# A routed two-layer kernel on one core: expert numbers loaded one at a time, and the last four blocks finished without GpSimd

## What was changed

1. **Single expert numbers.** In stage 1, ScalarE and TensorE load one number per block with `value_load` (39 loads each) in place of three loads of 13. `value_load` also puts a bound check of the register behind the load. SyncE keeps its chunks.
2. **Last four blocks without GpSimd** (ALONE = 4). The roots of blocks 18 to 21 are made by ScalarE (Sqrt of `ve2` into `sd2`) and VectorE (reciprocal into `rs2`): once for blocks 18 to 20, once for 21. These four blocks are stored by SyncE (six samples) and ScalarE (ten). GpSimd's last store is that of block 16.
3. **Roots of the first pairs behind the last gather.** `power(0, 4)`, one instruction for blocks 0 to 7, stands behind all gathers; before, `power(0, 2)` and `power(2, 2)` stood among them. FINISH moves: pairs 0 to 3 are finished at blocks 12 and 13 (two pairs each), 4 to 7 at blocks 14 to 17, pair 8 behind block 18, pair 9 behind block 20.
4. **Six lower gathers ahead** (EARLY = 6 for 4).

```diff
-EARLY = 4
+ALONE = 4
+EARLY = 6
-FINISH = {7: (0,), 8: (1,), 10: (2,), 11: (3,), 12: (4,), 13: (5,), 15: (6,), 17: (7,), 19: (8,)}
+FINISH = {12: (0, 1), 13: (2, 3), 14: (4,), 15: (5,), 16: (6,), 17: (7,)}
...
             def out_of_block(j, samples):
...
+            for j in range(1, NB2 - ALONE, 2):
+                out_of_block(j, samples_of(j, SPT))
+            here = samples_of(NB2 - ALONE, SPT + SPT // 2)
+            out_of_block(NB2 - ALONE, here[0:SPT])
+            out_of_block(NB2 - ALONE + 1, here[SPT:])
...
@@ GpSimd
-                if i == 11:
-                    power(0, 2)
-                if i == 14:
-                    power(2, 2)
...
+            power(0, 4)
             rows_out(0)
+            power(4, 1)
             rows_out(2)
-            power(4, 1)
+            power(5, 1)
             rows_out(4)
+            power(6, 1)
             rows_out(6)
-            power(5, 1)
             rows_out(8)
-            for m in range(5, NB2 // 2 - 2):
+            power(7, 1)
+            rows_out(10)
+            for m in range(6, (NB2 - ALONE) // 2 - 2):
                 rows_out(2 * m)
-                power(m + 1, 1)
-            power_of(NB2 - 2)
-            rows_out(NB2 - 4)
-            power_of(NB2 - 1)
-            rows_out(NB2 - 2)
+                power(m + 2, 1)
+            rows_out(NB2 - ALONE - 4)
+            rows_out(NB2 - ALONE - 2)
@@ ScalarE, weights1
-                if b % CHUNK == 0:
-                    some[:] = registers(ON_ACT, bexi[0:1, b:min(b + CHUNK, NB1)], E - 1)
-                e = some[b % CHUNK]
+                e = act.value_load(bexi[0:1, b:b + 1], min_val=0, max_val=E - 1)
@@ ScalarE, behind the last gelu
+            act.wait_ge(ve2_ready, NB2 // 2)
+            act.activation(sd2[:, 0:3], ve2[:, NB2 - ALONE:NB2 - 1], ACT.Sqrt).then_inc(sd2_ready, 1)
+            half = SPT * (NB2 - ALONE + 1) + SPT // 2
+            samples = nc.values_load_multi_w_load_instructions(samp[0:1, half:SPT * NB2], (ON_ACT,))[1]
+            act.wait_ge(ve2_ready, NB2 // 2 + 1)
+            act.activation(sd2[:, 3:4], ve2[:, NB2 - 1:NB2], ACT.Sqrt).then_inc(sd2_ready, 1)
+            for k, sample in enumerate(samples, SPT // 2):
...
@@ TensorE, down
-                if b % CHUNK == 0:
-                    some[:] = registers(ON_PE, bexi[0:1, b:min(b + CHUNK, NB1)], E - 1)
-                e = some[b % CHUNK]
+                e = pe.value_load(bexi[0:1, b:b + 1], min_val=0, max_val=E - 1)
@@ VectorE
+                if j == NB2 - ALONE:
+                    finish(j // 2 - 1)
                 if j == NB2 - 2:
+                    dve.wait_ge(sd2_ready, 1)
+                    dve.reciprocal(rs2[:, NB2 - ALONE:NB2 - 1], sd2[:, 0:3]).then_inc(rs2_ready, 2)
                     finish(NB2 // 2 - 2)
             finish_of(NB2 - 2)
+            dve.wait_ge(sd2_ready, 2)
+            dve.reciprocal(rs2[:, NB2 - 1:NB2], sd2[:, 3:4]).then_inc(rs2_ready, 1)
             summed(NB2 - 1)
             finish_of(NB2 - 1)
```

More of the change, by code:

```diff
@@ L145, in cond_seq_kernel @@
         pidxi = sb("pidxi", [P, 1], I32)
-        mhalf = sb("mhalf", [P, 4])
+        mhalf = sb("mhalf", [P, 8])
         ringq = sb("ringq", [1, 2, RING])
@@ L267, in cond_seq_kernel @@
         ve2, rs2 = (sb(n, [P, NB2]) for n in ("ve2", "rs2"))
+        sd2 = sb("sd2", [P, 4])
         YF = 3 * NT + P
@@ L331, in cond_seq_kernel @@
          up_ps, hidA_sb, hidB_sb, down_ps, es_ready, x2_ready, xT2_ps, xT2_sb, up2_ps, hid2_sb, down2_ps,
-         ve2_ready, rs2_ready, yo_ready, x_half, b_stats, b_aggr, n_yg, n_sum, turned, half_stored) = map(sem, """
+         ve2_ready, rs2_ready, yo_ready, x_half, b_stats, b_aggr, n_yg, n_sum, turned, sd2_ready, half_stored) = map(sem, """
          ld_uv ld_ids ld_small ld_w2 ld_w1 ld_wo ld_rows consts act_own dve_own pool_own gs_zero gs_gram gram_ready
@@ L339, in cond_seq_kernel @@
          row_T_ps row_T_sb up_ps hidA_sb hidB_sb down_ps es_ready x2_ready xT2_ps
-         xT2_sb up2_ps hid2_sb down2_ps ve2_ready rs2_ready yo_ready x_half b_stats b_aggr n_yg n_sum turned half_stored""".split())
+         xT2_sb up2_ps hid2_sb down2_ps ve2_ready rs2_ready yo_ready x_half b_stats b_aggr n_yg n_sum turned sd2_ready half_stored""".split())
         hg_ready = [sem(f"hg_ready{i}") for i in range(RING)]
@@ L446, in _, with out_of_block, samples_of @@
             blocks(NB1, step1)
[L448 to L452, removed]
+            def out_of_block(j, samples):
+                sp.wait_ge(yo_ready, min(j // 2, NB2 // 2 - 1) + 1)
+                for q, sample in enumerate(samples):
                     sp.dma_start(out[bass.ds(sample, 1), :, :].rearrange("s t d -> (s t) d"),
                                  yo[q * T:(q + 1) * T, j, :], bounds_check="skip_entire_dma").then_inc(yo_stored, 16)
[L456 to L460, removed]
+            def samples_of(j, n):
+                return nc.values_load_multi_w_load_instructions(samp[0:1, SPT * j:SPT * j + n], (ON_SP,))[1]
+            for j in range(1, NB2 - ALONE, 2):
[3 more added lines that the diff above has]
+            out_of_block(NB2 - ALONE + 1, here[SPT:])
+            sp.wait_ge(yo_stored, 16 * (SPT * (NB2 - ALONE) // 2 + SPT + SPT // 2))
+            sp.wait_ge(half_stored, 16 * (SPT // 2 + 2 * SPT))
+            sp.wait_ge(last_stored, 16 * ((NB2 - ALONE) // 2))
         @block.gpsimd
@@ L658, in _ @@
                 gather_y(i, 1)
-                if i == 11:
-                    power(0, 2)
-                if i == 14:
-                    power(2, 2)
-            def power_of(j):
-                pool.wait_ge(ve2_ready, NB2 // 2 + j - (NB2 - 2))
-                pool.tensor_tensor(rs2[:, j:j + 1], ve2[:, j:j + 1], mhalf[:, 0:1], ALU.pow).then_inc(rs2_ready, 1)
+            power(0, 4)
             rows_out(0)
+            power(4, 1)
             rows_out(2)
-            power(4, 1)
+            power(5, 1)
             rows_out(4)
+            power(6, 1)
             rows_out(6)
-            power(5, 1)
             rows_out(8)
-            for m in range(5, NB2 // 2 - 2):
+            power(7, 1)
+            rows_out(10)
+            for m in range(6, (NB2 - ALONE) // 2 - 2):
                 rows_out(2 * m)
-                power(m + 1, 1)
-            power_of(NB2 - 2)
-            rows_out(NB2 - 4)
-            power_of(NB2 - 1)
-            rows_out(NB2 - 2)
+                power(m + 2, 1)
+            rows_out(NB2 - ALONE - 4)
+            rows_out(NB2 - ALONE - 2)
         @block.scalar
@@ L801, in _ @@
             act.wait_ge(cst2_ready, 1)
-            some = []
             def hidden(b, r):
@@ L873, in _ @@
                 hidden2(j + 1, (j + 1) % RING)
[L875 to L878, removed]
+            act.wait_ge(ve2_ready, NB2 // 2)
[5 more added lines that the diff above has]
+            for k, sample in enumerate(samples, SPT // 2):
+                j, q = NB2 - ALONE + 1 + k // SPT, k % SPT
+                if q == 0 or k == SPT // 2:
+                    act.wait_ge(yo_ready, j - (NB2 - ALONE + 1) + (NB2 - ALONE) // 2 + 1)
                 act.dma_start(out[bass.ds(sample, 1), :, :].rearrange("s t d -> (s t) d"),
-                              yo[q * T:(q + 1) * T, last, :], bounds_check="skip_entire_dma").then_inc(half_stored, 16)
+                              yo[q * T:(q + 1) * T, j, :], bounds_check="skip_entire_dma").then_inc(half_stored, 16)
         @block.tensor
```

## The computation

```python
# L0: gated low-rank response (Gram-Schmidt of U and V), residual
# L1: layer norm, token norm per sample, style scale and shift, then
probs = softmax(h_flat @ router_w); gates, idx = top_k(probs, 2)    # per token
hid = relu(einsum('nd,edf->nef', h_flat, exp_w1) + exp_b1)          # 8 experts, 128 -> 512
eout = einsum('nef,efd->ned', hid, exp_w2) + exp_b2                 # 512 -> 128
x = x + sum over the two chosen experts of gate * eout
# L2: one expert per SAMPLE (ids given)
h = gelu(einsum('bsh,bhi->bsi', x, Wi[e]) + bi[e])
o = einsum('bsi,bih->bsh', h, Wo[e]) + bo[e] + x
y = (o - mean) * rsqrt(var + 1e-12) * gamma[e] + beta[e]            # over the 128 features
# L3: rotate each four features by the angles theta and phi of the sample
```

## Where the time went without the edit

| quantity | value |
|---|---|
| timed executions | 276.98 us median of 3 (275.7 to 277.11) |
| profiled execution | 278.15 us |
| its span | 276.4 us |
| stage 1, first up product to last bias add | about 106 to 190 us |
| stage 2, first combine to last finish | about 194 to 267 us |
| TensorE / VectorE / ScalarE / GpSimd busy | 215.7 / 180.4 / 123.1 / 132.7 us |

### Its profile

One profiled execution on the slowest core, in us unless ns is written; L12 is line 12 of the kernel. 1 busy time (PEld: TensorE's weight loads), 2 busy tenths in 40 slices (PEclk: granted clock), 3 DMA queues, 4 the chain that ended last, 5 costly groups with the idle time before them and its releaser, 6 DMA issues.

```text
span 276.4 us, 5874 instructions
## 1 busy us (share of the span) xinstructions
PE 215.7 (78%) x1481; PEld 186.1 (67%) x1481; DVE 180.4 (65%) x774; ACT 123.1 (45%) x386; POOL 132.7 (48%) x214
## 2 busy tenths in 40 slices
PE   3659779895989489999799979993747977699910
PEld 2136564284969248999699969983647866599910
DVE  4968865579275894677667757755217978568750
ACT  2324443543521644564745464633333636467700
POOL 4577777002371127444445434454754775444360
PEclk9965555569995555999999999999595999989995
DMA  0169149973543202434333423456333443345110
GB/s 14 39 166 296 40 126 313 343 215 106 149 88 93 76 0 61 104 107 92 102 85 99 104 78 99 112 117 184 89 83 114 116 124 101 109 116 178 27 38 0
DMA packets 38372, 31.14 MB, mean 113 GB/s; under 512 B 7042, under 2 KB 30892, under 8 KB 38340
## 3 DMA queue, kind: packets, MB, share of 16 engines
q1 hardware_dynamic: 32612, 19.75, 26.3%
q0 software_dynamic: 3136, 6.30, 8.6%
q10 hardware_dynamic: 2592, 4.72, 5.9%
HBM read 23.54 MB, written 7.60 MB: 113 GB/s over the span
## 4 chain that ended last, share of the span: by engine, by line
PE 51%; DVE 14%; POOL 13%; issue 8%; DMA 4%; another core or an unknown queue 4%; ACT 1%; POOLq 1%; SPq 0%; DVEq 0%
PE bank L1089 17%; PE bank L1111 12%; PE bank L1156 6%; POOL big L512 6%; PE bank L972 3%; DMA hg<-h_rows,map 2%; DVE late L1433 2%; PE bank L1083 2%; PE bank L1153 1%; PE bank L1013 1%; DVE x1r L1343 1%; POOL hg L616 1%; PE bank L1037 1%; PE bank L1016 1%
## 5 line engine op out<-in xcount | busy, mean ns | idle before, releaser
L616 POOL DMA_INDIRECT hg<-h_rows,map x39 | 37.1, 950 | 49.5 <-PE bank L1083 36.5
L1111 PE MATMUL bank<-w,hid 128*128 x312 | 42.5, 281 | 4.6 <-ACT hid L811 3.4
L1089 PE MATMUL bank<-hgT,ws 128*128 128x128 f32 x312 | 43.1, 283 | 0.6 <-issue 0.6
L1111 PEld LDWEIGHTS bank<-w,hid 128*128 128x128 f32 x312 | 38.8, 195 | 5.6 <-issue 5.5
L630 POOL DMA_INDIRECT big<-expert_rows,lohi x32 | 31.6, 987 | 20.7 <-issue 7.4
L1089 PEld LDWEIGHTS bank<-hgT,ws 128*128 128x128 f32 x312 | 39.6, 199 | 0.8 <-issue 0.8
L811 ACT ACTIVATE hid<-bank,bh 128x128 f32<-128x128 f32 x78 | 24.3, 364 | 34.5 <-PE bank L1089 25.0
L1499 DVE TENSOR_SCALAR hid<-bank,bh 128x128 f32<-128x128 f32 x78 | 23.8, 347 | 9.9 <-PE bank L1089 5.1
L852 ACT ACTIVATE hid<-bank,bh 128x128 f32<-128x128 f32 x88 | 25.2, 371 | 11.1 <-PE bank L1089 6.5
L1089 PE MATMUL bank<-big,ws 128*128 x176 | 28.0, 309 | 0.8 <-ACT big L840 0.8
L823 ACT ACTIVATE ws<-w 128x512 f32 x39 | 24.4, 629 | 9.1 <-issue 9.0
(11 more groups left out here) (345 smaller groups left out, 412.1 us busy)
## 6 DMA issues: line engine op xcount, KB each, us to landing
ws<-in_L_cond_Wi_dram ACTq DMA_DIRECT2D x18, 256.0 KB
b2blk<-in_L_cond_exp_b_dram SPq DMA_DIRECT2D x39, 64.0 KB
expert_rows<-es SPq DMA_DIRECT2D x39, 64.0 KB
expert_rows<-es SPq DMA_DIRECT2D x9, 256.0 KB
w<-in_L_cond_exp_w_dram SPq DMA_DIRECT2D x1, 2048.0 KB, 15.5
gb<-in_L_cond_gamma_dram SPq DMA_DIRECT2D x22, 64.0 KB, 3.9
gb<-in_L_cond_beta_dram SPq DMA_DIRECT2D x22, 64.0 KB, 4.0
h_rows<-big SPq DMA_DIRECT2D x4, 256.0 KB, 2.3
```

The source lines that it names most:

```text
L616: pool.indirect_dma_start(out=hg[:, b % RING, :], out_offset=None, in_=hdram, in_offset=bass.IndirectOffsetOnAxis(ap=map1[:, b:b + 1], axi ...
L1089: last = mm(ps[2 + 2 * (c // 2) + u][:, c % 2 * P:(c % 2 + 1) * P], ws[:, w, c * P:(c + 1) * P], rows, start=True, stop=True)
L1111: last = mm(ps[6 + u][:, 0:D], hid[:, u, c, :], w2[:, bass.ds(e, 1), c, :], start=(c == 0), stop=(c == FC - 1))
```

## Timing with the edit

The kernel now needs 4.3% less time.

The kernel after takes 265.3 us in the median of ten runs (263.66 to 269.11), the kernel before 277.04 (275.7 to 278.81). The ratio is 0.957, with a 95% interval of 0.953 to 0.961. The forecast was 265.8.

The account below looks back on a forecast made before the run. TensorE was taken to bound stage 1 and GpSimd's closing drain the end; 5.0 + 0.8 + 5.4 = 11.2 us off the profiled 278.15 gives 266.95, hence a 265.8 us median (1.17 lower), range 263.0 to 270.0.

Parts of the forecast that it names:

- Single loads: Stage 1: removing the long steps at loads of 13 gains 4.8 to 5.05 us, taken as 5.0.
- what hides them: Stage 1: TensorE's sequencer runs 2.2 us ahead, ScalarE idles 0.78; a 0.44 us load with check costs nothing.
- loads show: Stage 1 rivals: loads show in part, 268 to 270 us, chance 0.07; not hidden at all, 282.8 us, chance 0.04.
- Early gathers: Start of stage 2: two more gathers fit GpSimd's idle time; gain between 0 and 0.8 us, taken as 0.35.
- Roots and FINISH: Stage 2: moving a 0.60 us finish off the chain gains 0.45 us, between -0.5 and 0.6.
- Both stage 2 edits together: Stage 2: early gathers plus moved roots and finishes gain 0.8 us.
- Tail: End of kernel: GpSimd's earlier last store lets it end at 271.0 in place of 276.4; gain 5.4 us, between 0 and 5.8.
- What the drain waits for: Closing barrier: not known; GpSimd's drain was taken to end 8.1 us behind its last store, gain bounds 0 and 5.7.
- About level: End of kernel: direct stores end at 269.7 to 271.4, GpSimd's drain at 270.5 to 271.1.
- the rival in which they become the end: Tail: stores of ScalarE and SyncE run 1 to 3 us over and end last, 267 to 269 us; chance 0.15.
- the upper bound of 0.41: Tail: time per ScalarE DMA, some 0.1 us above SyncE's 0.31, against 0.20 as the lower figure.
- a sign of being wrong: Tail: ScalarE's last DMA issued later than 1.5 us behind the last finish would show the prediction wrong.

Follow-up runs that it names:

- e1: Kernel before with only the single loads of expert numbers on TensorE and ScalarE: 273.27 us, ratio 0.986 to the kernel before.
- e2: Kernel after with the chunks of 13 expert numbers back in place of single loads: ratio 0.968 to the kernel before.
- e3: Kernel after with four early lower gathers in place of six: 267.8 us, ratio 0.965 to the kernel before.
- e5: Kernel after with the old places of finishes and roots and four early lower gathers: 267.25 us, ratio 0.965 to the kernel before.
- e4: Kernel after with finishes and roots of the first pairs back in their old places: 263.85 us, ratio 0.9515 to the kernel before.
- e7: Kernel after with a small GpSimd fill behind its last store, held back until the last finish: ratio 0.962 to the kernel before.
- e9: e4 with eight early lower gathers in place of six: 272.78 us, ratio 0.980 to the kernel before.
- e8: Kernel after with each of TensorE's 39 stage 1 expert-number loads done three times: 304.54 us.
- e11: Kernel after with each of TensorE's 39 stage 1 expert-number loads done twice: 279.03 us, ratio 1.001 to the kernel before.

## Looking back

### Why the prediction came out, step by step

**Single loads: 5.0 forecast, 4.0 measured** (e1, between 2.9 and 5.2; 3.0 by e2). The removed steps were sized rightly: stage 1 of e1 ends 5.4 us earlier in its trace. But "what hides them" was wrong. I took a lead of 2.2 us from one load of 13, and by it three loads (1.4 us) would have hidden too. They cost 39 us. A lead is spent once; a load in every block must fit into the block, and the sequencer has 1.89 - 1.00 - 0.64 = 0.25 us to spare. The rival "loads show" was closer than its 0.07 and 0.04 said.

The Trainium skill, "DMA: Bandwidth & Descriptors", section "Latency and other measured facts", gives a floor of some 600 ns for a `tensor_load`. The TENSOR_LOAD rows here have 0.30 us, so the measurement decides; 0.64 is the pitch of load and check together.

**Early gathers: 0.35 forecast, 2.2 to 3.7 measured** (e3 against after, e5 against e4). This step was mis-sized, and its mechanism was missing. I saw GpSimd's idle time and one multiply-add of VectorE. What the two gathers do is larger, in both directions. The last addition of stage 1 stands at 184.3 to 186.7 us with four gathers (e1, e3, e5), at 188.2 to 188.8 with six (after, e4, e7) and at 195.5 with eight (e9): the gathers hold up the end of stage 1. The rows show how long. The last early gather and the ReLU that ScalarE had to wait for, in the timelines of after and of e3:

```profile
181.84 0.94 POOL L638 DMA_INDIRECT big<-expert_rows,lohi  x1 [0.30 <-issue]
...
184.14 1.14 ACT L810 ACTIVATE hid<-bank,bh 128x128 f32<-128x128 f32 x4 [5.92 <-PE bank L1090]
```
```profile
178.23 0.94 POOL L638 DMA_INDIRECT big<-expert_rows,lohi  x1 [0.30 <-issue]
...
180.38 0.62 ACT L810 ACTIVATE hid<-bank,bh 128x128 f32<-128x128 f32 x2 [3.87 <-remote]
```

The ReLU starts 1.36 and 1.21 us behind the end of the train of gathers, though its product had ended at 178.95 and 177.75. In every trace of this case, the one of before included, ScalarE's first long wait at this place ends 0.7 to 1.5 us behind the train's end (in e9 the train has a gap of 1.2 us behind its fourth gather, and the first wait ends there). So two gathers more, 1.25 us apart, mean a wait that is longer by about their time, and the prediction had put this cost at nothing. The third moments of stage 2 (block 2) stand at 207.6 to 208.6, at 205.2 to 206.5, and at 211.9. So six win more in the first blocks than they lose, and eight lose more. (Each of these figures is of one profiled execution.) GpSimd's other gathers do not wait for the later end of stage 1: in after they go on at 185.00, while the last three blocks' stores are issued at 184.97, 187.38 and 189.08. So these gathers do not need all blocks stored, as the description of the kernel has it. That the number of gathers decides is shown. How a train of gathers holds back what the ReLUs wait for, while TensorE's own rows run on, is not; the ends of these rows are modelled, so they can't settle it.

**Roots and FINISH: 0.45 forecast, 0 to -1.5 measured** (e5 against e3, e4 against after). The one finish on the chain that it removes may be worth what I said (no run has it alone), but this term charged the change only for VectorE's time; SyncE's nine odd blocks behind block 12 stood in a rival alone. All stores of the odd blocks now wait for block 12, and SyncE is still working off that backlog when the kernel ends. Both stage 2 edits together brought 2.2 us in place of 0.8, by either path (0 + 2.2 and 3.7 - 1.5).

**Tail: 5.4 forecast, 5.7 measured** (e5 against e1). GpSimd's nine stores and five roots took 15.5 us (15.4 forecast), back to back. The table load stood directly behind the last gelu and took 1.28, the root 0.20, the reciprocal 0.15 to 0.18. The drain ended 7.9 us behind the last store (8.1). What the drain waits for was open in the prediction. It is not the store, as the text took it, but the last instruction, which happened to be that store. "About level" was off by 1.5 us: the direct stores end last, so the rival in which they become the end came partly true. SyncE's were taken at 0.31 us each and stood 0.59 apart. ScalarE's took 0.39 us each, close to the upper bound of 0.41; seven of its ten were left behind the last finish in place of four, and the last was issued 2.4 us behind it. The prediction had named more than 1.5 us there as a sign of being wrong, and this sign appeared. (Its own working gave 269.8 for these stores; four of 0.41 behind 267.0 end at 268.6.)

**Sum.** 4.0 + 5.7 + 3.7 - 1.5 = 11.9 us against 11.2. A loss of 1.0 in stage 1 stands against 1.4 more in stage 2 and 0.3 in the tail. The median was met because misses of both signs nearly cancel. Since each step was taken as the difference of two runs along one path, their sum has to give the whole; and as each ratio is uncertain by 1.0 to 1.3 us, only the term of the gathers is off its forecast by more than that on both paths.

### What to carry to other kernels

An instruction that returns in every block is hidden by what its sequencer has left in a block, not by how far it once ran ahead: count the sequencer's own work per block first. Work put into an engine's idle time can still cost elsewhere by the transfers it starts; vary the number before keeping it, as four, six and eight gathers differ by up to 8 us and not in one direction (e5, e4, e9). GpSimd should be given its last instruction early where its closing drain ends last, and stores are better not saved up for a queue that also has the last ones, though e4's 1.5 us for this is within the overlap of two intervals.

### What the runs showed of the hardware that was not expected

GpSimd's drain at the end of the program ends 7.9 us behind its last instruction, also when that is a fill of 128x2 elements that takes 0.10 us and all its stores have been issued 5 us earlier (e7). TensorE's sequencer spends 0.64 us on one checked register load, and 1.00 us per block on all else, 17 weight loads and 17 matmuls with their waits (e8, e11). In the stalls at the end of stage 1 VectorE and ScalarE resume together, 5.2 us after the timeline has shown the end of the product they wait for (after: the up product of 177.89 ends at 178.95 and is followed by its ReLUs at 184.14 on both). It goes with trains of gathers: at the start of stage 1 of after, seven gathers of rows stand 1.25 us apart up to 109.91, and the ReLUs of a product that ended at 109.33 start at 111.33; in the middle of the stage, with 0.96 us between gathers, a ReLU starts 0.03 us behind its product (141.03 and 141.06). Removing SyncE's weight loads did not end the stall; how a train does this stays open.
